# Causal scores of linear-form attention on 64x32 tiles, without the blocks that the mask zeroes

**Trace summary.** One profiled execution on the slowest core, in us unless ns is written; L12 is line 12 of the kernel. 1 busy time (PEld: TensorE's weight loads), 2 busy tenths in 40 slices (PEclk: granted clock), 3 DMA queues, 4 the chain that ended last, 5 costly groups with the idle time before them and its releaser, 6 DMA issues.

```text
span 350.1 us, 10940 instructions
## 1 busy us (share of the span) xinstructions
PE 333.8 (95%) x4767; PEld 218.9 (63%) x4767; DVE 184.4 (53%) x300; ACT 164.8 (47%) x294; POOL 57.2 (16%) x129
## 2 busy tenths in 40 slices
PE   8899999989999999999997999996999999999993
PEld 4478998977777777777765767653544435444531
DVE  0322338645355656544556445552756667667673
ACT  1222464444445555454465435533565657445631
POOL 0000020404222232223302121100201101110100
PEclk9699999999999999999999999998999999999998
DMA  8999880010000000000000400000000700000001
GB/s 216 405 391 368 351 341 25 3 33 2 4 2 3 2 4 2 3 2 5 2 2 2 112 16 3 2 2 0 2 0 3 144 19 21 30 32 2 30 32 60
DMA packets 10626, 23.41 MB, mean 67 GB/s; under 512 B 4892, under 2 KB 7236, under 8 KB 9556
## 3 DMA queue, kind: packets, MB, share of 16 engines
q1 hardware_dynamic: 8098, 21.56, 17.7%
q10 hardware_dynamic: 2482, 1.16, 1.4%
HBM read 20.58 MB, written 2.13 MB: 65 GB/s over the span
## 4 chain that ended last, share of the span: by engine, by line
PE 89%; DVE 5%; DMA 3%; issue 1%; ACT 1%; SPq 0%; ACTq 0%; DVEq 0%
PE bank L709 87%; DMA x_sb<-in_x 3%; PE bank L1036 2%; DVE rstd L522 1%; DVE s_t L486 1%; DVE h2w L650 1%; DVE o_sb L514 1%; DVE x_t L524 0%; ACT w_t L356 0%; PE bank L886 0%; ACT std L369 0%; SPq L184 0%; DVE y_sb L658 0%; DVE var L664 0%; DVE o_ln L673 0%
## 5 line engine op out<-in xcount | busy, mean ns | idle before, releaser
L356 ACT ACTIVATE w_t<-bank 128x512 f32<-128x512 f32 x64 | 34.7, 595 | 59.5 <-PE bank L709 59.4
L709 PE MATMUL bank<-x_sb,a_w 64*64 64x256 f32 (+1 forms) x1024 | 58.8, 380 | 0.9 <-DMA x_sb<-in_x 0.9
L650 DVE SCALAR_TENSOR_TENSOR h2w<-bank,nb,w_bc 128x512 f32<-128x512 f32 x64 | 45.1, 746 | 25.5 <-PE bank L709 25.1
L709 PEld LDWEIGHTS bank<-x_sb,a_w 64*64 64x64 f32 x1024 | 48.3, 136 | 10.2 <-issue 2.4
L514 DVE TENSOR_TENSOR o_sb<-bank,dup 128x512 f32<-128x512 f32 x64 | 41.1, 684 | 24.4 <-PE bank L709 24.3
L709 PE MATMUL bank<-h,w_s 64*64 64x512 f32 x256 | 43.9, 594 | 0.4 <-DVE h2w L650 0.4
L709 PE MATMUL bank<-x_t,w_s 64*64 64x512 f32 x256 | 41.9, 603 | 0.0
L425 ACT ACTIVATE h<-bank,scb 128x512 f32<-128x512 f32 x32 | 24.9, 778 | 32.7 <-PE bank L709 32.7
L486 DVE COPY s_t<-bank 64x256 f32<-64x256 f32 x32 | 19.6, 612 | 37.9 <-PE bank L709 37.6
L332 ACT ACTIVATE s_t<-bank 64x256 f32<-64x256 f32 x32 | 19.9, 623 | 41.1 <-PE bank L709 40.8
L344 ACT ACTIVATE q_sb<-bank 128x512 f32<-128x512 f32 x64 | 34.9, 607 | 4.0 <-PE bank L709 4.0
(11 more groups left out here) (102 smaller groups left out, 339.6 us busy)
## 6 DMA issues: line engine op xcount, KB each, us to landing
x_sb<-in_x SPq DMA_DIRECT2D x8, 1152.0 KB, 9.2
x_sb<-in_x SPq DMA_DIRECT2D x8, 896.0 KB, 11.8
w_bc<-w_dram SPq DMA_DIRECT2D x4, 512.0 KB, 7.0
result<-o_ln SPq DMA_DIRECT2D x8, 256.0 KB, 2.1
g_bc<-in_L_ffn_g ACTq DMA_DIRECT2D x1, 256.0 KB, 15.2
s_bc<-in_L_ffn_v ACTq DMA_DIRECT2D x1, 256.0 KB, 15.5
wg<-in_L_tok_W ACTq DMA_DIRECT2D x2, 72.0 KB
wg<-in_L_tok_W SPq DMA_DIRECT2D x2, 72.0 KB
```

What stands on the lines that cost most here:

```text
L356: nc.scalar.activation(dst, bank[w_bank[j]][:, :].rearrange("p (k h t) -> p k h t", k=2, h=HP), ACT.Copy).then_inc(w_done, 1)
L650: nc.vector.scalar_tensor_tensor(h2w[:, n % 2, j, ep, :], bank[z2_ring[i % 3]][:, :], nb2[:, ep:ep + 1], w_bc[:, ep, cols], ALU.max, ALU.m ...
L709: return nc.tensor.matmul(o, lhs_t, rhs, start=start, stop=stop, skip_group_check=True)
```

**Starting point.**

- median of 3 runs: 351.6 us (349.92 to 353.42)
- profiled execution, its time and its span: 351.93 us, 350.1 us
- TensorE busy (PE): 333.8 us, 95%
- VectorE, ScalarE busy: 184.4 us (53%), 164.8 us (47%)
- TensorE's share of the chain that ended last: 89%
- TensorE busy between 125 and 145 us, in the attention: 20.00 of 20.00 us
- granted TensorE clock: 0.982 of full speed over the run, 1.00 from 125 to 145 us

**Task.**

```python
# s: (8, 1024, 64) tokens, from a short DFT of x and one weight
qs    = einsum('bti,hij->bhtj', s, Q)            # 8 heads
Omega = einsum('bhtj,buj->bhtu', qs, s)
Omega = Omega * tril(ones(n_t, n_t))             # key u counts for query t only if u <= t
es    = einsum('hij,buj->bhui', E, s)
h     = layernorm(s + einsum('bhtu,bhui->bti', Omega, es))
# then a gated mixture of 8 two-layer experts and a second layernorm
```

**Patch.**

`scores` splits the 64 keys of a sub-chunk in an early and a late half of 32. The early half is multiplied with all 64 queries of four heads (256 columns), the late half only with the last 32 (128 columns). Each product goes to a tile of 64 rows and 32 columns. Even sub-chunks keep their key halves in order over the partitions; odd ones hold the late half first. So the mask gets a second form, rolled by 32 rows, and `token_rows` writes odd sub-chunks as two blocks of 32 keys, also on 64x32 tiles, while its even sub-chunks stay on 64x64. The blocks not multiplied are left as the bank holds them and multiplied by the mask's zeros. The dummy matmuls of `keep_clock` now write the score banks and bank 4.

```diff
-        dup = sb("dup", [128, 4, D])
+        dup = sb("dup", [128, 5, D])
...
+        def key_rows(j, k, late):
+            at = 64 * j + 32 * ((k + late) % 2)
+            return slice(at, at + 32)
...  mask_scores (VectorE)
-                    nc.vector.tensor_tensor(o_sb[:, hh % 2, h2, :].rearrange("p (a t) -> p a t", t=CH),
-                                            bank[p_bank[h2]][:, :].rearrange("p (a t) -> p a t", t=CH),
-                                            mask.unsqueeze(1).broadcast_to((128, 2 * HP, CH)),
+                    nc.vector.tensor_tensor(o_sb[:, hh % 2, h2, :].rearrange("p (i h t) -> p i h t", i=2, h=HP),
+                                            bank[p_bank[h2]][:, :].rearrange("p (i h t) -> p i h t", i=2, h=HP),
+                                            masks.unsqueeze(2).broadcast_to((128, 2, HP, CH)),
...  keep_clock (TensorE)
-            keep_clock(3)
+            keep_clock((p_bank[0], p_bank[1], p_bank[0]))
...
-            keep_clock(2)
+            keep_clock((4, 4))
...  scores
-                    at = slice(GT * c + CH * k, GT * c + CH * k + CH)
-                    for j in range(2):
-                        for h2 in range(2):
-                            last = mm(bank[p_bank[h2]][ROWS[j], GT * i:GT * i + GT].rearrange("p (h t) -> p h t", h=HP),
-                                      s_t[ROWS[h2], 2 * p + j, at],
-                                      q_sb[ROWS[h2], m % 2, j, :, CH * k:CH * k + CH])
-                            if i == 1 and j == 1:
-                                last.then_inc(sc_mm, 1)
+                    for late in range(2):
+                        at = GT * c + CH * k + 32 * late
+                        for j in range(2):
+                            rows = key_rows(j, i, late)
+                            for h2 in range(2):
+                                dst = bank[p_bank[h2]][rows, GT * i:GT * i + GT].rearrange("p (h t) -> p h t", h=HP)
+                                last = mm(dst[:, :, 32 * late:CH], s_t[ROWS[h2], 2 * p + j, at:at + 32],
+                                          q_sb[ROWS[h2], m % 2, j, :, CH * k + 32 * late:CH * k + CH])
+                                if i == 1 and j == 1 and late == 1:
+                                    last.then_inc(sc_mm, 1)
...  token_rows
-                    at = slice(GT * c + CH * k, GT * c + CH * k + CH)
                     for j in range(2):
-                        last = mm(bank[f_bank][ROWS[j], GT + D * k:GT + D * k + D], s_t[ROWS[1 - j], 2 * p + j, at],
-                                  id64[ROWS[1 - j], :])
+                        dst = bank[f_bank][:, GT + D * k:GT + D * k + D]
+                        at = GT * c + CH * k
+                        if k % 2 == 0:
+                            mm(dst[ROWS[j], :], s_t[ROWS[1 - j], 2 * p + j, at:at + CH], id64[ROWS[1 - j], :])
+                        else:
+                            for late in range(2):
+                                last = mm(dst[key_rows(j, k, late), :],
+                                          s_t[ROWS[1 - j], 2 * p + j, at + 32 * late:at + 32 * late + 32],
+                                          id64[ROWS[1 - j], :])
```

More of the change, by code:

```diff
@@ L77, in build @@
         eps_bn = sb("eps_bn", [128, 1])
-        id64, mask, ones, c_mat = [dup[:, i, :] for i in range(4)]
+        id64, ones, c_mat = [dup[:, i, :] for i in (0, 3, 4)]
+        masks = dup[:, 1:3, :]
         with ExitStack() as early:
@@ L709, in mm, with keep_clock @@
                 return nc.tensor.matmul(o, lhs_t, rhs, start=start, stop=stop, skip_group_check=True)
-            def keep_clock(n):
-                for _ in range(n):
-                    mm(bank[unit_bank(1)][:, :], warm[:, 0:128], warm[:, :])
+            def keep_clock(at):
+                for i in at:
+                    mm(bank[i][:, :], warm[:, 0:128], warm[:, :])
             pe.wait_ge(warm_zeroed, 1)
-            keep_clock(3)
+            keep_clock((p_bank[0], p_bank[1], p_bank[0]))
             pe.wait_ge(wg_loaded, 64)
@@ L1082, in _constants @@
     center = np.eye(D) - 1.0 / D
-    dup = np.stack([np.eye(D), np.triu(np.ones((D, D))), np.full((D, D), 1.0 / D), center], axis=1)
+    mask = np.triu(np.ones((D, D)))
+    dup = np.stack([np.eye(D), mask, np.roll(mask, 32, axis=0), np.full((D, D), 1.0 / D), center], axis=1)
     dup = np.concatenate([dup, dup])
```

**Outcome.** Slower: a run takes 3.8% more time than it did.

The changed kernel took 363.98 us, median of 4 runs (362.65 to 367.81), against 351.01 us before (349.92 to 353.42, 4 runs). The ratio is 1.0378, with a 95% interval of 1.0275 to 1.0481: it is slower by about 13 us.

A forecast was written before the change was run, and what follows sets the result against it. The prediction took TensorE to bound the attention: scores +4 us and token_rows +13 us, VectorE and ScalarE nothing, sum +17 us at full size, some switches perhaps cheaper. It named 366 us, slower, range 354 to 373 us.

The forecast's parts named there:

- each switch between 64x64 and 64x32 tiles: TensorE, scores and token_rows: each change between these tile shapes was expected to cost 0.17 us for emptying the array.
- Eight tiles side by side bring scores to 0.64 us: Scores stage, per half: 0.86 us falls to 0.64 us if eight tiles run side by side; 6.8 us saved over 32 times.
- Scores lose 0.13 us a half: Scores: switches in and out, +0.34 us, less 0.21 us saved, give +0.13 us, 32 times, +4 us.
- Token rows lose 0.9 us a call: token_rows with variance: four switches and lost overlap take 0.48 us to 1.43 us, about 14 times, +13 us.
- The sum, +17 us: Whole kernel: scores +4 us and token_rows +13 us, with nothing added by VectorE and ScalarE.
- some switches may cost nearer 0.1 us: Reservation on the switches' price: cheaper ones would take 4 to 6 us off the sum.
- The prediction's own rival: Tile switches: changing column size alone, with 64 rows kept, empties nothing, so 346 us; faster by over 1% had chance 0.14.
- VectorE and ScalarE absorbed and added nothing: VectorE and ScalarE, busy half the time, were expected to absorb the change and add nothing to the time.

**Why the prediction was right, and where its sum was off.**

It said 366 us (354 to 373), slower; the kernel took 363.98 us against 351.01 us. A "switch" here is a change of the tile shape from one matmul to the next; a "step" is one of the 16 of the attention.

**The main cause, as forecast: each switch between 64x64 and 64x32 tiles costs TensorE about 0.15 us, and the change adds eight of them to a step of 10 us.** TensorE bounds the attention (20.00 of 20.00 us busy between 125 and 145 us, before and after), so a step grew from 10.02 to 11.03 us, and the 15 steps between the first and last start of the outputs stage from 152.1 to 163.7 us, +11.6 us. The 1.01 us of a step add up as follows: four switches around the two halves of scores, 0.61 us; four in the token rows, 0.54 us, of which the first, from variance into the first narrow block, is only 0.10 us; 0.27 us because three blocks no longer run beside variance; less 0.41 us for the score columns left out. One of the 15 steps grew by 0.09 us only: there TensorE had waited 2.21 us for the gate from VectorE and now waited 1.29 us. The direct proof is a reordering: with the four sub-chunks of the token-row copy taken as 0, 2, 1, 3, so that equal tiles stand together, two of the eight switches went, the step fell to 10.63 us and the kernel took 359.2 us. The order also put one block of 0.107 us back beside variance; the other 0.29 us are two switches at 0.15 us. A second measure agrees: two kernels whose scores had as many matmuls and as much tile time, one on 64x32 tiles and one on 64x64, with the token rows on 64x64 in both, had steps of 10.22 and 9.61 us, 0.15 us for each of the four switches.

The Trainium skill, in "TensorEngine Tiling (Array Packing)", section "Key Properties", states that a change of the tiling mode, not of the tile alone, drains the TensorE. The traces agree, as far as modelled ends can show it: a stage on tiles of another shape starts 0.06 to 0.07 us before the modelled end of the last record of the stage ahead (135.62 against 134.60 + 1.09 us into the narrow scores), one of the same shape some 0.2 us before it (133.29 against 132.43 + 1.04 us, in the run whose scores stayed on 64x64).

**"Eight tiles side by side bring scores to 0.64 us": right.** Scores took 0.81 us up to the start of the next stage; with 0.64 us for the columns that leaves 0.17 us for the way out. No trace separates the two, but with 0.64 us the switches around scores come to 0.15 us each, the same as in the token rows. With the same share of columns left out but the tiles kept at 64x64, the stage took 0.66 us, the step fell to 9.61 us, and the kernel ran at 0.9803 of the time before (0.9695 to 0.9911). The saving is real; the two switches around it ate it.

**"Scores lose 0.13 us a half": right in sign, a third too large.** With the changed scores alone (token rows copied on 64x64 tiles) the step was 10.22 us, so +0.20 us for two halves or 0.10 us each, and the kernel took 352.74 us, ratio 1.0047. The switch had been priced at 0.17 us from the way into the 128x64 outputs; between 64x64 and 64x32 it is nearer 0.15 us, and as two switches less 0.21 us are a small difference, an error of 0.02 us in each shows as a third of it.

**"Token rows lose 0.9 us a call": right mechanism, 0.14 us too large.** The switches are the larger part: variance and token rows went from 0.48 to 1.29 us, +0.81 us where +0.95 had been worked out. Three switches were 0.147 us each and the way in from variance 0.10 us, where 0.17 us had been put for all four. With the token rows alone changed the step was 10.81 us and the kernel took 361.87 us. With every sub-chunk copied on 64x32 tiles, 64 matmuls more than in the changed kernel but two switches a call instead of four, the step fell to 10.86 us. Three blocks, narrow, wide and narrow, with three switches took 0.76 us, four narrow blocks with one switch 0.58 us; both give 0.15 us a switch.

**The sum, +17 us, was too large; +13.0 us was measured.** The mis-sized term is the switch, 0.17 us where 0.15 us was measured: over 8 switches a step and 16 steps that is 2.6 us. The cheap way in from variance adds 0.05 us a call to this. The prediction allowed for it ("some switches may cost nearer 0.1 us"), which puts its own sum at 363 to 365 us, and named 366 us. A part of the gap is the clock and no merit of the sum: the changed kernel ran in 362.66 us at a mean granted clock of 0.997, and the one execution of the kernel before at such a clock, 0.998, took 348.50 us. At equal clock the loss is 14.2 us, from one execution of each.

**The prediction's own rival, that a change of the columns alone costs nothing, so that the kernel takes 346 us, fell with the 0.15 us above.** About that time, 346.38 us, was taken by the kernel that left out as many score columns and kept its tiles at 64x64.

**A second rival, that the further matmuls cost by their number, fell too.** Spread over 320 further matmuls the 13 us are 41 ns each. The scores hold 256 of them and cost 1.7 us; 256 further ones on 64x64 tiles left the step shorter by 0.4 us; 64 further ones in the token rows, with two switches fewer, shortened it by 0.17 us; and the reordering, which adds none and removes none, won 0.4 us a step.

**VectorE and ScalarE absorbed and added nothing: right.** The mask's operation took 685 ns against 684 ns.

One thing hides part of the loss in the two profiled executions, whose spans differ by 10.8 us only. The first outputs start came at 90.58 us in the changed kernel and at 90.02 us in the kernel before, although the changed one had by then done four changed calls of the token rows and four halves of changed scores; with the changed scores alone, at a mean clock of 0.998 against 0.997, it came at 88.14 us. The kernel before had a lower clock at the start of its execution, shown below. From the last outputs start to the end the kernel before took 108.0 us at a clock of 0.97, the changed one 106.6 us at 0.99. Why the clock differs was not tested. The change also let the dummy matmuls at the start write other banks, and no run changes these alone; the step times, at a clock of 1.00, do not hang on it.

**What to carry to other kernels.**

A smaller tile of TensorE pays only by the run of matmuls that stay on it: weigh the tile time saved between two changes of shape against two times 0.15 us. Here 0.21 us stood against 0.31 us, so the saving of a quarter of a stage was a loss. Where shapes must mix, put equal ones next to each other: the order 0, 2, 1, 3 instead of 0, 1, 2, 3 won back 0.4 us of each step at no cost; and look for what a data layout chosen for one stage does to its other writers, since four fifths of this loss lay in a copy that saves nothing itself.

**What the runs showed of the hardware that was not expected.**

- A change of the number of columns alone, with 64 rows kept, costs as much as the change of rows: 0.15 us between 64x64 and 64x32, against 0.17 us from 64x64 into 128x64 (128.20 to 129.23 us in the trace before, 0.86 us of it columns). The prediction had put both at 0.17 us.
- The number of fp32 matmuls hardly matters down to these sizes: 32 records on 64x64 tiles with 96 columns each took 0.66 us, 21 ns a record, where the columns alone need 0.64 us.
- The granted clock in the first 17 us differs from execution to execution and moves the time. The kernel before, its profiled execution, then the changed one, in stretches of 2 us (the columns are busy us and records of PE, PEld, DVE, ACT and POOL, then the granted clock, the DMA share and GB/s):

```profile
11.00:13.00 2.00, 1.11 (x5) 0.34 (x8) 1.25 (x2) 0.20 (x1) 0.00 (x0) 0.50 1.03 427
13.00:15.00 2.00, 2.00 (x24) 1.35 (x20) 0.00 (x0) 0.00 (x0) 0.00 (x0) 0.50 1.02 405
```

```profile
11.00:13.00 2.00, 0.19 (x5) 0.16 (x8) 1.60 (x3) 0.54 (x2) 0.00 (x0) 1.00 1.01 421
13.00:15.00 2.00, 2.00 (x40) 1.70 (x43) 0.00 (x0) 0.00 (x0) 0.00 (x0) 1.00 1.01 408
```

From 13 to 15 us TensorE put out 24 matmul records at 1.2 GHz in the first and 40 at 2.4 GHz in the second. In the first the clock was down already at 0.64 between 9 and 11 us, while TensorE was busy with the dummy matmuls; these ended at 11.7 us, and it then waited 0.9 us for x. In the second they ended at 11.1 us and the wait was 1.8 us, with the clock at 1.00 throughout. It is not the program alone: the kernel with all token rows narrow is the changed kernel up to its first token rows at 33 us, and in its execution the clock was 0.50 from 9 to 11 us. The mean clock of a whole execution goes with its time: ten runs of one kernel (the changed scores alone) go from 351.21 us at 0.998 to 354.75 us at 0.983, which is more than what its change costs. How much of that is the start, no trace of these ten shows. For a difference of half a per cent the step time of the trace is the sharper measure.
